# Pairwise bilinear products: another order of loads, subtractions and transposes at the head

**Trace summary.** The page is one execution under the profiler, slowest core; times in us unless marked ns, Lnnn a source line. Parts: engine busy times, 40 slices in busy tenths (PEclk is TensorE's granted clock), DMA queues, the critical chain, the costliest instruction groups (busy, mean ns, idle before and its releaser), DMA issues.

```text
span 269.1 us, 3834 instructions
## 1 busy us (share of the span) xinstructions
PE 213.1 (79%) x1284; PEld 170.4 (63%) x1308; DVE 171.6 (64%) x331; ACT 140.8 (52%) x235; POOL 181.7 (68%) x161
## 2 busy tenths in 40 slices
PE   7219667999999997979797988989797979997000
PEld 2107346788888785868586877878686868875000
DVE  3605999478777685767658584858576667788000
ACT  4506856475666755656473828383746566433000
POOL 5000537498989896979696978797878787768000
PEclk9757998699999999999999999999999999999555
DMA  7992353809999999999999999999999999999991
GB/s 248 424 382 85 117 231 137 295 1 429 362 438 416 428 423 432 418 447 401 447 402 450 394 443 400 448 399 446 395 445 401 430 411 386 418 456 404 413 374 45
DMA packets 12888, 97.69 MB, mean 363 GB/s; under 512 B 1861, under 2 KB 2373, under 8 KB 8773
## 3 DMA queue, kind: packets, MB, share of 16 engines
q1 hardware_dynamic: 12005, 92.13, 82.8%
q10 hardware_dynamic: 864, 5.33, 4.9%
HBM read 12.18 MB, written 85.20 MB: 362 GB/s over the span
## 4 chain that ended last, share of the span: by engine, by line
DMA 36%; PE 36%; DVE 8%; issue 5%; POOL 3%; ACT 2%; SPq 1%; POOLq 1%
DMA x_sb<-in_r_x_dram 31%; PE slot L443 16%; PE slot L435 13%; PE turned L427 7%; DVE out_sb L355 4%; DMA bias_rows<-b_parts 4%; DVE W_stack L345 3%; POOL out_sb L212 3%; DMA b_sb<-in_L_rec_b_dram 2%; ACT x_stack L265 1%; POOLq L99 1%; SPq L165 1%; SPq L174 0%; POOL x_parts L202 0%; ACT t_sb L273 0%
## 5 line engine op out<-in xcount | busy, mean ns | idle before, releaser
L355 DVE TENSOR_TENSOR out_sb<-slot,x_sb 128x544 f32<-128x544 f32 (+19 forms) x308 | 153.3, 555 | 70.4 <-PE slot L443 67.1
L443 PE MATMUL slot<-W_stack,x_stack 128*128 128x512 f32 (+15 forms) x560 | 143.1, 367 | 4.7 <-DVE W_stack L345 4.7
L212 POOL TENSOR_TENSOR out_sb<-t_sb,x_sb 128x768 f32<-128x768 f32 (+2 forms) x92 | 117.0, 1296 | 36.4 <-issue 18.8
L427 PE MATMUL turned<-ident_r,x_parts 128*128 128x128 f32 x400 | 106.7, 330 | 18.5 <-ACT x_stack L265 14.0
L435 PE MATMUL slot<-bias_rows,ones 128*128 128x512 bf16 (+1 forms) x312 | 108.3, 389 | 9.9 <-DMA bias_rows<-b_parts 8.5
L443 PEld LDWEIGHTS slot<-W_stack,x_stack 128*128 128x128 f32 x560 | 99.1, 197 | 17.8 <-issue 3.2
L427 PEld LDWEIGHTS turned<-ident_r,x_parts 128*128 128x128 f32 x400 | 78.6, 201 | 24.1 <-ACT x_stack L265 17.0
L265 ACT ACTIVATE x_stack<-turned 128x512 fp32r<-128x512 f32 (+1 forms) x112 | 59.7, 547 | 47.5 <-PE turned L427 47.2
L202 POOL TENSOR_TENSOR x_parts<-x_sb,x_parts 128x384 fp32r<-128x384 f32 (+2 forms) x60 | 63.7, 1075 | 30.1 <-ACT x_parts L257 30.0
L273 ACT ACTIVATE t_sb<-slot 128x1024 f32<-128x1024 f32 x46 | 47.2, 1026 | 31.2 <-PE slot L443 31.2
L435 PEld LDWEIGHTS slot<-bias_rows,ones 128*128 128x128 bf16 x336 | 31.9, 98 | 31.1 <-issue 9.8
(11 more groups left out here) (12 smaller groups left out, 3.6 us busy)
## 6 DMA issues: line engine op xcount, KB each, us to landing
out_dram<-out_sb SPq DMA_DIRECT2D x14, 2816.0 KB, 14.8
out_dram<-out_sb SPq DMA_DIRECT2D x14, 1504.0 KB, 14.9
out_dram<-out_sb SPq DMA_DIRECT2D x14, 880.0 KB, 17.1
x_sb<-in_r_x_dram SPq DMA_DIRECT2D x16, 416.0 KB, 15.6
out_dram<-out_sb SPq DMA_DIRECT2D x2, 784.0 KB, 9.9
out_sb<-in_L_rec_W_dram ACTq DMA_DIRECT2D x1, 1536.0 KB, 13.1
out_dram<-out_sb SPq DMA_DIRECT2D x2, 720.0 KB, 7.2
out_sb<-in_L_rec_W_dram ACTq DMA_DIRECT2D x1, 1360.0 KB, 16.9
```

The costliest lines, as they stand in the source:

```text
L212: last = nc.gpsimd.tensor_tensor(out_sb[t % 2][:, a:a + w], t_sb[n % 2][:, at:at + w], x_sb[t % RING][:, i + 1:F, :].rearrange("p f d -> p ...
L355: last = nc.vector.tensor_tensor(out_sb[t % 2][:, a:a + w], slot[(t * NU + u) % SLOTS][:, at:at + w], x_sb[t % RING][:, i + 1:F, :].rearra ...
L427: done = nc.tensor.matmul(turned[j % T_BANKS][:, at:at + P], x_parts[t % 2][:, i, :, :].rearrange("p r d -> p (r d)"), ident_r[:, :], star ...
L443: done = nc.tensor.matmul(slot[(t * NU + u) % SLOTS][:, a:z], x_stack[t % 2][:, place[i] * P:(place[i] + 1) * P], W_stack[:, unit_at[u] + ...
```

**Timings so far.**

| what | value |
|---|---|
| time, median of 3 | 270.67 us |
| span of the profiled execution | 269.1 us |
| busy: TensorE matmul | 213.1 us (79%) |
| busy: VectorE, ScalarE, GpSimd | 171.6, 140.8, 181.7 us (64, 52, 68%) |
| moved by DMA | 97.69 MB, mean 363 GB/s |
| written to HBM | 85.20 MB |
| chain that ended last | DMA 36%, PE 36%, DVE 8%, issue 5% |

**Reference program.**

```python
# x: (2048, 26, 32), W: (325, 32, 32), b: (325, 32), all float32
I, J = np.triu_indices(26, k=1)
v_i, v_j = x[:, I, :], x[:, J, :]
t = einsum('bpd,ped->bpe', v_i, W) + b[None]
y = t * v_j                                   # (2048, 325, 32)
```

**Modification.** The loads of W move from ScalarE's queue to SyncE's, except the first; the last three are issued after the bias rows, and the load of the bias itself goes first on ScalarE's queue. GpSimd makes the low part of W's steps 5, 7 and 9. The pieces in which x is split have other bounds. By the end of tile 0, 16 of tile 1's 25 fields are transposed and not all 25, and this distance stays for every later tile: ScalarE's and GpSimd's work on x is put later to match, and `x_high` waits for the transposes of its own piece only. Tile 1 is stored in the nine pieces of the last tile.

```diff
-    PIECES = [(5, 13), (0, 5), (13, 19), (19, F - 1)]
+    PIECES = [(7, 12), (0, 7), (12, 19), (19, F - 1)]
...
+    W_GPS = (5, 7, 9)
     W_LOADS = [(0, 1), (1, 2), (2, 4), (4, 6), (6, 9), (9, NW)]
...
-    FIRST_TURNS = [4, 4, 4, 3, 2, 0, 5, 5, 5, 5, 5]
+    FIRST_TURNS = [4, 4, 4, 3, 2, 0, 0, 3, 4, 4, 5]
     USUAL_TURNS = [3, 2, 2, 2, 2, 2, 2, 2, 2, 3, 3]
...
     def stores_of(t):
-        return FIRST if t == 0 else LAST if t == TILES - 1 else STORES
+        return FIRST if t == 0 else LAST if t in (1, TILES - 1) else STORES
+
+    def w_vec(k):
+        return sum(n not in W_GPS for n in range(k + 1))
+
+    def w_gps(k):
+        return sum(n in W_GPS for n in range(k + 1))
...
+        def load_w(eng, c):
+            lo, hi = W_LOADS[c]
+            a, z = W_STEPS[lo][0], W_STEPS[hi - 1][1]
+            eng.dma_start(W_raw[:, a:z], W[:, a:z]).then_inc(w_in[c], 16)
...
         def _(sp):
             load_x(sp, 0)
-            sp.dma_start(b_sb[:, :], b).then_inc(b_in, 16)
+            load_w(sp, 1)
+            load_w(sp, 2)
             load_x(sp, 1)
             sp.wait_ge(bias_zero, 1)
             for part, done in enumerate((1, 3, 4)):
                 sp.wait_ge(b_split, done)
                 sp.dma_start(bias_rows[part:part + 3 * GROUPS - 2:3, :], b_parts[:, part, :]).then_inc(bias_in, 16)
+            for c in range(3, len(W_LOADS)):
+                load_w(sp, c)
             load_x(sp, 2)
             load_x(sp, 3)
...
+            def w_low(k):
+                a, z = W_STEPS[k]
+                pool.wait_ge(w_high_done, k + 1)
+
+                if w_gps(k) > 1:
+                    pool.wait_ge(w_low_gps, w_gps(k) - 1)
+                nc.gpsimd.tensor_tensor(W_stack[P // 2:P, a:z], W_raw[P // 2:P, a:z], W_stack[P // 2:P, a:z].bitcast(fp32),
+                                        ALU.subtract).then_inc(w_low_gps, 1)
...
-            for p in range(NP):
-                x_low(1, p)
+            x_low(1, 0)
+            x_low(1, 1)
+            pool.wait_ge(low_done, 2)
+            w_low(5)
+            w_low(7)
+            w_low(9)
+            pool.wait_ge(w_low_gps, 3)
+            x_low(1, 2)
             pool.wait_ge(x_in[0], 16)
             multiply(0, 8)
-            for p in range(NP):
-                x_low(2, p)
-            pool.wait_ge(w_low_done, NW)
+            x_low(1, 3)
+            x_low(2, 0)
+            pool.wait_ge(w_low_vec, w_vec(NW - 1))
             for t in range(1, TILES):
                 pool.wait_ge(x_in[t % RING], 16 * (t // RING + 1))
+                x_low(t + 1, 1)
                 multiply(t, 1)
+                x_low(t + 1, 2)
+                x_low(t + 1, 3)
+                multiply(t, 5)
                 x_low(t + 2, 0)
-                x_low(t + 2, 1)
-                multiply(t, 5)
-                x_low(t + 2, 2)
                 multiply(t, 8)
-                x_low(t + 2, 3)
...
         def _(act):
-            for c, (lo, hi) in enumerate(W_LOADS):
-                a, z = W_STEPS[lo][0], W_STEPS[hi - 1][1]
-                act.dma_start(W_raw[:, a:z], W[:, a:z]).then_inc(w_in[c], 16)
+            act.dma_start(b_sb[:, :], b).then_inc(b_in, 16)
+            load_w(act, 0)
...
-                    act.wait_ge(x_turned, (t - 1) * NT)
+                    act.wait_ge(x_turned, (t - 2) * NT + max(turn_of[i] for i in range(*PIECES[p])) + 1)
...
             for t in range(1, TILES):
+                x_high(t + 1, 1)
+                x_empty(t, 4)
+                copy(t, 1)
+                x_high(t + 1, 2)
+                x_empty(t, 5)
+                x_empty(t, 6)
+                x_high(t + 1, 3)
                 x_empty(t + 1, 0)
-                copy(t, 1)
+                copy(t, 5)
+                x_empty(t + 1, 1)
                 x_high(t + 2, 0)
-                x_empty(t + 1, 1)
-                x_high(t + 2, 1)
+                copy(t, 8)
                 x_empty(t + 1, 2)
-                copy(t, 5)
-                x_high(t + 2, 2)
                 x_empty(t + 1, 3)
-                x_high(t + 2, 3)
-                copy(t, 8)
-                x_empty(t + 1, 4)
-                x_empty(t + 1, 5)
-                x_empty(t + 1, 6)
...
             w_low(4)
             multiply(0, 1)
-            w_low(5)
             multiply(0, 2)
             w_low(6)
             multiply(0, 3)
-            w_low(7)
             multiply(0, 4)
             w_low(8)
             multiply(0, 5)
-            w_low(9)
             multiply(0, 6)
             w_low(10)
+            w_low(11)
             multiply(0, 7)
-            w_low(11)
             multiply(0, 9)
             multiply(0, 10)
+            dve.wait_ge(w_low_gps, w_gps(NW - 1))
...
                     if t == 0:
-                        pe.wait_ge(w_low_done, u + 2)
+                        pe.wait_ge(w_low_vec, w_vec(u + 1))
+                        if w_gps(u + 1):
+                            pe.wait_ge(w_low_gps, w_gps(u + 1))
```

More of the change, by code:

```diff
@@ L137, in pairwise_bilinear_kernel @@
         w_high_done = sem("w_high_done")
-        w_low_done = sem("w_low_done")
+        w_low_vec = sem("w_low_vec")
+        w_low_gps = sem("w_low_gps")
         x_turned = sem("x_turned")
@@ L279, in _ @@
             x_high(0, 1)
-            x_empty(0, 1)
             x_high(0, 2)
             w_high(2)
+            x_empty(0, 1)
             x_high(0, 3)
@@ L285, in _ @@
             w_high(3)
+            w_high(4)
+            x_high(1, 0)
             x_empty(0, 3)
-            w_high(4)
+            w_high(5)
             x_empty(0, 4)
-            w_high(5)
+            x_high(1, 1)
+            w_high(6)
             x_empty(0, 5)
             x_empty(0, 6)
-            w_high(6)
-            x_high(1, 0)
             w_high(7)
-            x_high(1, 1)
             w_high(8)
+            w_high(9)
+            w_high(10)
             x_high(1, 2)
-            w_high(9)
-            x_high(1, 3)
[L300 to L304, removed]
+            x_empty(1, 0)
+            w_high(11)
+            x_empty(1, 1)
+            x_empty(1, 2)
+            copy(0, 8)
+            x_high(1, 3)
             x_empty(1, 3)
-            copy(0, 8)
             x_high(2, 0)
[L308 to L313, removed]
-            for t in range(1, TILES):
+            for t in range(1, TILES):
+                x_high(t + 1, 1)
[5 more added lines that the diff above has]
+                x_high(t + 1, 3)
                 x_empty(t + 1, 0)
-                copy(t, 1)
+                copy(t, 5)
+                x_empty(t + 1, 1)
                 x_high(t + 2, 0)
-                x_empty(t + 1, 1)
-                x_high(t + 2, 1)
+                copy(t, 8)
                 x_empty(t + 1, 2)
-                copy(t, 5)
-                x_high(t + 2, 2)
                 x_empty(t + 1, 3)
-                x_high(t + 2, 3)
-                copy(t, 8)
-                x_empty(t + 1, 4)
-                x_empty(t + 1, 5)
-                x_empty(t + 1, 6)
         @block.vector
@@ L345, in w_low @@
                 nc.vector.tensor_tensor(W_stack[P // 2:P, a:z], W_raw[P // 2:P, a:z], W_stack[P // 2:P, a:z].bitcast(fp32),
-                                        ALU.subtract).then_inc(w_low_done, 1)
+                                        ALU.subtract).then_inc(w_low_vec, 1)
             def multiply(t, u):
```

**Effect.** Run time went down by 3.8%.

The changed kernel took 260.74 us (median of 4 runs, 259.22 to 261.50) against 270.75 us beside it: a ratio of 0.9622, 95% interval 0.9577 to 0.9668, or 10.0 us less. The profiled execution has a span of 258.7 us (before 269.1).

The account below looks back on a forecast made before the run. The prediction took transfers at 424 GB/s to bound the kernel from 60.5 us, and before that how early tiles 1 and 2 can be stored. 8.5 + 2.7 + 1.5 = 12.7 us off 270.67 gave 258 us, range 253 to 264.

Parts of the forecast that it names:

- the order of the loads: Head: bias rows, landing at 19.35 us behind all of W, would land at an estimated 10.5 us; 8.5 us won.
- finer stores of tile 1: Head: transfers start some 6 us earlier, but a gap reopens as tile 2 waits for GpSimd's second unit; 1.5 us counted.
- carried to the end: From 60.5 us transfers run without a break at 424 GB/s, so the 12.7 us won ahead of that stay won.
- the shorter tile 0: Tile 0, set by VectorE: three subtractions of 1.23 us leave it, 3.7 us, of which 2.7 us were counted.
- the transposes: Nine moved transposes only relieve the head; the steady stage holds them, 12.24 us of TensorE against about 13.5 us of transfers.
- case for a slower kernel: Steady stage: GpSimd falls below the 13.5 us pace, 0.8 us more a tile for 15 tiles, about 271.5 us; chance 0.07.

**Why the prediction was right, and where it was wrong.**

The prediction was 258 us, in a range of 253 to 264: 8.5 us from the order of the loads, 2.7 us from three subtractions of W moved from VectorE to GpSimd, and 1.5 us from finer stores of tile 1, all in the head and so carried to the end. Measured were 260.74 us.

- **The main cause.** The 10.0 us come from the order of the loads. Before, the 63 KB of bias rows landed at 19.35 us, with 5.3 MB of W issued ahead of them, and TensorE could not begin a unit. With 3.9 MB of W issued behind them, the first bias matmul runs at 10.04 us in place of 19.49. With this order alone put into the kernel before, it took 260.94 us (ratio 0.9616, interval 0.9588 to 0.9645), the time of the whole change; with this order alone taken out of the changed kernel it took 270.21 us. The prediction's 8.5 us for this term was short: the first matmul moved by 9.45 us, and the order alone took 10.4 us off the time by the medians (271.29 us for the kernel before beside it) and 9.5 us by the profiled spans.
- **Why it is carried to the end.** From about 60 us on the transfers fill the time at 424 GB/s before and 427 after, with the same bytes. So the time follows from the bytes that the head has moved: 33.6 MB by 100 us in place of 29.3, which at 424 GB/s is 10.1 us (an estimate), against 10.4 us between the spans; with the loads alone 33.5 MB. In that kernel tile 1's first long store went out at 50.32 us in place of 59.84, 9.5 us earlier. This step held.
- **Order, not queue.** With the three late loads of W issued early from ScalarE's queue and all else as changed, the bias rows, with only 1.9 MB ahead of them on their own queue, still took 12.32 us from their last issue to landing, and the kernel 270.54 us (ratio 0.9984, interval 0.9964 to 1.0004). The earlier load of the bias and the new queue of W's first loads show no worth of their own. The Trainium skill, in "DMA: Bandwidth & Descriptors", Queues, rings and completion order, says that each DMA engine takes turns between the queues that have work for it, a packet at a time. The trace agrees that the two queues share the engines: by 19 us one had moved 4.32 MB and the other 2.57. But the rows came in at 18.8 us, when W was nearly all in, and the measurement decides.
- **Wrong: the shorter tile 0.** The prediction took three subtractions of 1.23 us off VectorE and counted 2.7 us of that at the end. With all subtractions put back on VectorE the kernel took 261.61 us, within the interval of the change, and tile 2's first store came 0.6 us later. GpSimd could begin its first subtraction only at 18.66 us, behind two pieces of x, and took 3.31 us for it where VectorE takes 1.22, part of it held up by VectorE's own subtraction. TensorE stood still for 3.49 us. That wait replaced six short waits for VectorE, 3.9 us together with all subtractions there: the expected gain had turned into a new wait.
- **Wrong: the transposes.** The prediction let nine moved transposes relieve the head, with room for them in the steady stage. The loads, pieces and transposes without the rest gave 261.58 us against 260.94 for the loads alone. Tile 0 ended 1.6 us earlier on TensorE, but tile 1 could not begin earlier: its first product ran at 38.91 against 38.44 us. With the transposes, the last piece of tile 1's x is made by GpSimd only after its product of tile 0's unit 8 (2.49 us), and TensorE waited 2.9 us for it (3.2 in the changed kernel), where with the loads alone it waited 0.9 us for GpSimd at that point. The path into tile 1 ran through that product and the piece behind it, and the prediction, which named transposes that wait for GpSimd only as a danger to the later pace, had no such path in the head. Whether this piece ahead of the product would save the 1.6 us was not tried.
- **Near the edge: the pace of the steady stage.** The prediction's case for a slower kernel was that a tile could fall below the pace of 13.5 us through GpSimd's work. TensorE now ends a tile every 13.24 us (51.73 to 64.97) in place of 12.24, and the chain of work that ended last goes through TensorE and GpSimd (DMA 2% of it, 36% before). A tile's 5.75 MB take about 13.5 us at 424 GB/s (an estimate), so the slower pace stays hidden, by some 0.3 us. The transposes do have room there, but no more than that. The figure of 271.5 us for that case was also added up wrongly: 15 tiles at 0.8 us are 12 us on top of 258, or 270.
- **Wrong in its size: the finer stores of tile 1.** They were counted at 1.5 us. In three pieces tile 1's transfers began 5.2 us later, and the kernel took 261.62 us: 0.9 us more by the medians, 0.5 us by the ratios, which the noise does not separate from nothing. The reason given for cutting the term down was the right one: tile 2's first store waits for GpSimd's second product, which begins at 60.78 us and takes 2.53 us; the store goes out at 63.39 us, and the engines run dry ahead of it (share 0.34 from 60 to 65 us with the finer stores).
- **Together.** Counted were 8.5 + 2.7 + 1.5 = 12.7 us. The order of the loads alone gave 9.5 to 10.4 us, 1 to 2 us more than its 8.5, and the other parts, counted at 4.2 us, gave nothing that shows beside it. The two errors partly cancel, and that is luck: the time of 260.74 us lies inside the range because the one large term was right in its mechanism and near in its size. With the loads as before, the other parts gave some 1 us (270.21 against 271.29 us).

**What to carry to other kernels.**

A small load that everything waits for belongs ahead of the bulk in time: another queue did not protect it here (270.54 us against 260.74), as the loads on both queues share the engines. Where transfers fill the rest of the time, compare kernels by the bytes that they have moved once all of them are saturated: 4.3 MB more by 100 us were worth the 10 us, while a single event misleads, as tile 0's end (11.8 us earlier) or tile 2's first store (8.8 us). When a tile is shortened, follow what the next one waits for: here a piece of x behind a product on GpSimd kept the next tile from starting any earlier. Before a share of one engine's work is given to another, compare the time at which the other can begin and its time for that very operation, not its idle share.

**What the runs showed of the hardware.**

Two subtractions with both operands in SBUF, one on VectorE and one on GpSimd, lengthen each other. In the run with the late loads of W on the other queue, this is VectorE:

```profile
27.38 2.94 DVE L369 TENSOR_TENSOR W_stack<-out_sb,W_stack 64x1024 fp32r<-64x1024 f32 x1
30.35 2.48 DVE L379 TENSOR_TENSOR out_sb<-slot,x_sb 128x608 f32<-128x608 f32 x4
32.86 3.27 DVE L369 TENSOR_TENSOR W_stack<-out_sb,W_stack 64x1024 fp32r<-64x1024 f32 x1
```

and these are GpSimd's first and third subtractions there:

```profile
26.89 2.35 POOL L217 TENSOR_TENSOR W_stack<-out_sb,W_stack 64x1024 fp32r<-64x1024 f32 x1
...
32.70 2.35 POOL L217 TENSOR_TENSOR W_stack<-out_sb,W_stack 64x1024 fp32r<-64x1024 f32 x1
```

VectorE's takes 1.22 us when none of GpSimd's runs beside it. The one that begins at 27.38 us, inside GpSimd's (26.89 to 29.24), takes 2.94 us; waiting until 29.24 and then working for 1.22 us would end at 30.46, and it ends at 30.32. The next, at 32.86 us, lies inside GpSimd's third (32.70 to 35.05): 35.05 + 1.22 gives 36.27, and it ends at 36.13. The other way round, in the changed kernel, GpSimd's of 18.66 us lies behind one of VectorE's that ran from 18.53 to 19.75 us: it ends at 21.97, where 19.75 + 2.35 gives 22.10. The products, which read one operand from PSUM, kept their length beside GpSimd (four in 2.48 us, two in 1.29 us elsewhere). The Trainium skill, in "SBUF — State Buffer", Who interferes with whom, says that a VectorE instruction with two SBUF inputs contends with a GpSimd instruction that reads SBUF, and that the shared ports are an exclusive lock. These rows agree, in that whichever began second ended, to within 0.15 us, as if it had waited for the whole of the other.

The bias rows' 12.32 us to landing are more than equal shares of the engines for the two queues would give. With 1.9 MB ahead of the rows on their own queue and as much of the other queue's 4.2 MB beside it, 3.8 MB would be through in 9 us at 424 GB/s (an estimate), by some 11 us; the rows landed at 18.8 us. Whether their pieces of under 200 bytes each had to wait for a long packet of W in turn was not tried.
